# Two transformer layers on one chip: folding and weight loads of layer 1 and of feed-forward 0 moved into earlier stages

## What was changed

- Attention 0: each value product is emitted one chunk later; the last one of a tile follows the weighing of the next tile. The background work of the last chunk follows the weighing. Five buffers for transposed weights instead of four.
- `xnT` and the ternary weights of feed-forward 0 share one tile `big`. From tile 17 on, when the first half of `xnT` is read no more, w1 is loaded over it.
- Feed-forward 0 and 1: x is loaded four tiles ahead (was three), before the biases; the maximum of h is taken in four parts; quantization of x is emitted after the next tile's first chunk; the background work of a tile is spread 1, 1, 0, 2 over its chunks (was 1 each).
- Folding of layer 1 is done by `fold1`, one step for each tile of feed-forward 0 (a load, a cast, 8 matmuls of 32 columns or 2 of 512, an eviction on ScalarE, a store), and goes through DRAM; its setup only loads the results.
- Ternary weights of feed-forward 1 are loaded during attention 1, from tile 16 on.

The diff, cut to its core:

```diff
@@ build
+            big = self.sb("big", [128, 32768], BF16, ph)
+            w8 = big[:].bitcast(F8)
+            w1q = w8[:, 0:32768].rearrange("p (c h) -> p c h", c=8)
+            w2q = w8[:, 32768:65536].rearrange("p (c h) -> p c h", c=32)
+            w1_rdy = self.l0_attn(big, w1q)
+            self.ffn(0, (w1q, w2q, w1_rdy, None))
@@ l0_attn
-            xnT = sb("xnT", [128, NB, 8, 512], BF16)
+            xnT = big[:, 0:NB * 4096].rearrange("p (b c k) -> p b c k", b=NB, c=8)
...
+                def load_w1(c):
+                    w1_rdy.append(put("sy", lambda e: e.dma_start(
+                        out=w1q[:, :, c * 1024:c * 1024 + 1024].bitcast(U8),
+                        in_=d["wq1_0"].rearrange("p (c h) -> p c h", c=8)
+                        [:, :, c * 1024:c * 1024 + 1024]),
+                        [zT_free[HALF - 1]] + self.tern_rdy[0, 0], "w1c%d" % c, 16))
+                def weigh_next(i):
+                    weigh(i)
+                    background(later[0])
+                    later[0] = 0
...
                     if c == NC - 1:
                         zT_free[i] = mm
-                    background(CW * c + CW - lo)
+                        later[0] += CW * c + CW - lo
+                    else:
+                        background(CW * c + CW - lo)
...
                 for i in range(NT):
                     if i + 2 < NT:
                         form_z(i + 2)
+                    if i > HALF and i % 2 and len(w1_rdy) < 4:
+                        load_w1(len(w1_rdy))
                     mm = None
+                    left = []
                     for c in range(first(i), NC):
                         if i + 1 < NT and c >= first(i + 1):
                             scores(i + 1, c)
+                        left.append(c)
+                        if len(left) > 1:
+                            mm = product(i, left.pop(0))
+                    if i + 1 < NT:
+                        weigh_next(i + 1)
+                    for c in left:
                         mm = product(i, c)
-                    if i + 1 < NT:
-                        weigh(i + 1)
                     finish_tile(i, mm)
@@ layer1
+            wqa_rdy = put("sy", lambda e: e.dma_start(out=wqa[:], in_=d["wqa"]), (),
+                          "w1c0", 16)
+            woa_rdy = put("sy", lambda e: e.dma_start(
+                out=woa[:], in_=d["woa"].rearrange("c p n -> p c n")), (), "lb", 16)
...
-            w1_rdy = [put("sy", lambda e, c=c: e.dma_start(
-                out=w1q[:, :, c * 1024:c * 1024 + 1024].bitcast(U8),
...
-                for c in range(4)]
-            w2_rdy = put("sy", lambda e: e.dma_start(
...
-            self.barrier_q()
-            wph.close()
...
+                    if i >= NT // 2 and i % 2 == 0:
+                        load_ternary((i - NT // 2) // 2)
@@ fold1 (new; one step per yield)
+        for m in range(len(items) + 1):
+            if m > 0:
+                matmuls(m - 1, cast)
+            if m < len(items):
+                cast = put("s", lambda e: e.activation(
+                    out=wb[:], in_=fst[:], func=AF.Copy, bias=0.0, scale=1.0),
+                    [ld[m], wfree[0]], "s")
+                if m + 1 < len(items):
+                    load(m + 1, cast)
+            yield
@@ ffn
-        NX = 5
+        NX = 6
...
+            def h_max(t, c):
+                put("v", lambda e: e.tensor_reduce(
+                    out=st[t % 4][:, 16 + c:17 + c], in_=h[:, c * 1024:c * 1024 + 1024],
+                    axis=AX.X, op=ALU.max, apply_absolute_value=True), [gelus[t, c]])
+            def quant_h(t):
                 s, k = st[t % 4], t % 2
+                for c in (2, 3):
+                    h_max(t, c)
+                me.vdrain()
                 put("v", lambda e: e.tensor_reduce(
-                    out=s[:, 10:11], in_=h[:], axis=AX.X, op=ALU.max,
-                    apply_absolute_value=True), [gel])
+                    out=s[:, 10:11], in_=s[:, 16:20], axis=AX.X, op=ALU.max))
...
-            for t in range(3):
+            for t in range(min(4, NT)):
                 load_x(t)
+            if L == 0:
...
+                for dest, name in ((gar, "gam0"), (ber, "bet0"), (b1r, "b1_0"),
+                                   (b2r, "b2_0")):
+                    brd[name] = put("sy", lambda e, dest=dest, name=name: e.dma_start(
+                        out=dest[:], in_=d[name].partition_broadcast(128)), (), "lb", 16)
...
             for t in range(NT + 2):
                 for c in range(4):
                     if t < NT:
-                        gel = ffn1_chunk(t, c)
-                    for _ in range(-(-32 // NT)):
-                        if bg is not None:
-                            next(bg, None)
-                    if c == 0 and t >= 2:
-                        rstd = epilogue(t - 2)
+                        ffn1_chunk(t, c)
+                    if c == 0:
+                        if rdy is not None:
+                            quant_x(t + 1, rdy)
+                        rdy = None
+                        if t >= 2:
+                            rstd = epilogue(t - 2)
                     if c == 1 and t + 2 < NT:
                         rdy = front(t + 2)
+                    if c >= 2 and t < NT:
+                        h_max(t, c - 2)
                     if c == 2 and t >= 2:
                         finish_tile(t - 2, rstd)
+                    if bg is not None:
+                        for _ in range((1, 1, 0, 2)[c] * -(-32 // NT)):
+                            next(bg, None)
                 if t >= 1 and t - 1 < NT:
                     ffn2(t - 1)
+                if bg is not None and t >= 2:
+                    spare[0] = t % 2
+                    next(bf, None)
                 if t < NT:
-                    quant_h(t, gel)
-                if t + 2 < NT:
-                    quant_x(t + 2, rdy)
-                if t + 3 < NT:
-                    load_x(t + 3)
+                    quant_h(t)
+                if t + 4 < NT:
+                    load_x(t + 4)
```

More of the change, by code:

```diff
@@ L60, in __init__ @@
                     "wq%d_%d" % (k, L), [128, 8 * HID], U8).ap()
+        d["wqa"] = nc.dram_tensor("wqa", [128, 8, 256], BF16).ap()
+        d["woa"] = nc.dram_tensor("woa", [2, 128, D], BF16).ap()
         d["out"] = nc.dram_tensor("out", [T, D], F32, kind=eo).ap()
@@ L81, in __init__ @@
         self.sw = [sb("sw%d" % k, [128, 4], F32) for k in range(2)]
+        self.tern_rdy = {}
         self.q = {k: [] for k in ("sy", "v", "s", "t", "g")}
@@ L127, in build @@
         self.setup_consts()
[L128 to L131, removed]
+        with contextlib.ExitStack() as ph:
+            big = self.sb("big", [128, 32768], BF16, ph)
[4 more added lines that the diff above has]
+            self.ffn(0, (w1q, w2q, w1_rdy, None))
         if "l1" in self.phases:
@@ L176, in setup_consts, with l0_attn @@
         self.barrier()
-    def l0_attn(self):
+    def l0_attn(self, big, w1q):
         me, d, put = self, self.d, self.put
@@ L321, in l0_attn @@
                 pp = [sb("pp%d" % k, [128, T], BF16, ph) for k in range(2)]
-                pT = [sb("pT%d" % k, [128, CW // 128, 128], BF16, ph) for k in range(4)]
+                pT = [sb("pT%d" % k, [128, CW // 128, 128], BF16, ph) for k in range(5)]
                 zb = [sb("zb%d" % k, [128, D], BF16, ph) for k in range(2)]
@@ L347, in l0_attn @@
                 z_rdy, zb_free, zT_free = {}, {}, {}
[L348 removed]
+                pp_free, pT_free, pT_rdy = {}, [None] * 5, {}
                 den_rdy, dn_free, fa_free = {}, {}, {}
@@ L352, in l0_attn @@
                 pT_n = [0]
+                later = [0]
+                w1_rdy = []
+                HALF = min(16, NT)
+                def load_w1(c):
[8 more added lines that the diff above has]
+                    later[0] = 0
                 def first(i):
@@ L427, in weigh @@
                         row = pp[p][:, lo:CW * c + CW]
-                        n = pT_n[0] % 4
+                        n = pT_n[0] % 5
                         pT_n[0] += 1
@@ L507, in l0_attn @@
                     scores(0, c)
-                weigh(0)
+                weigh_next(0)
                 if NT > 1:
@@ L523, in l0_attn @@
                     pass
+                while len(w1_rdy) < 4:
+                    load_w1(len(w1_rdy))
                 self.barrier_q()
+                return w1_rdy
     def layer1(self):
@@ L557, in layer1 @@
             half = self.neghalf
[L558 to L568, removed]
+            wsm = sbi("wsm", [128, 2, 8, 64], F32)
             put("v", lambda e: e.memset(kT2[:], 0.0))
@@ L605, in layer1 @@
                 in_=wsm[:, 0].rearrange("p c (g l) -> p c g l", g=2)), [sml, c0])
[L606 to L656, removed]
@@ L667, in layer1, with load_ternary @@
-            wph.close()
+            smc = put("v", lambda e: e.tensor_copy(out=wvd[:], in_=wsm[:, 1]), (), "v")
+            w1_rdy, w2_rdy = [], []
```

(122 more changed lines are left out.)

31 lines of the change are left out of this document (14 added, 17 removed), and 4 rows, old and new, of the table kind.

## The program it belongs to

```python
# layer 0, attention: one head, upper triangle kept (scores == 0 -> masked)
xn = layernorm(x); q, k, v = split(xn @ W)
s = triu(q @ k.T / 32); x = x + layernorm(softmax(where(s == 0, -9e15, s)) @ v)
# layer 0, feed-forward: ternary weights, activations rounded to 8 bits by row maximum
y = layernorm(layernorm(x)) * gamma + beta
h = gelu(qlinear(y, w1, b1)); x = x + layernorm(qlinear(h, w2, b2))
# layer 1, attention: 8 heads, 2 latent key/value groups of 32, causal
# scores use (wq @ wk_up) and wk_down, the output uses (wv_up @ wo) and wv_down
# layer 1, feed-forward: as in layer 0, without biases, gamma and beta
```

## The kernel as it stood

| what | us |
|---|---|
| median of 3 timed runs | 4350.27 (4317.23 to 4360.84) |
| profiled execution: its own time, span of its slowest core | 4315.78, 4314.3 |
| TensorE busy in the span | 3524.9 (82%) |
| VectorE, ScalarE, GpSimd busy | 2541.5, 1582.5, 897.6 |

### Profiler output for the unedited kernel

How to read it: one execution, slowest core, us unless ns; L and a number is a source line. 1 busy time by engine, 2 the same in 40 slices (tenths; PEclk the granted TensorE clock), 3 DMA queues, 4 the chain that set the end, 5 groups by cost and what they waited for, 6 DMA issues and landing times.

```text
span 4314.3 us, 51830 instructions; the slowest of 8 cores (4282.1 to 4314.3 us)
## 1 busy us (share of the span) xinstructions
PE 3524.9 (82%) x16088; PEld 1550.7 (36%) x16088; DVE 2541.5 (59%) x3120; ACT 1582.5 (37%) x2210; POOL 897.6 (21%) x1111
## 2 busy tenths in 40 slices
PE   5978788774588988988923778889999699999998
PEld 2433333321233333433411333334443244444443
DVE  3423233322577777777644668888895366666664
ACT  3234543442122433223411346666678211111111
POOL 1101011113233322322212433222121111111111
PEclk9989899887799999999966889999999899999999
DMA  8656666655555555555553321111100233333332
GB/s 232 120 141 166 166 172 167 168 160 157 168 139 127 153 145 150 136 137 149 153 154 110 91 75 63 56 54 52 32 31 22 52 88 88 88 88 85 87 88 57
DMA packets 632492, 492.74 MB, mean 114 GB/s; under 512 B 528032, under 2 KB 552608, under 8 KB 631840
## 3 DMA queue, kind: packets, MB, share of 16 engines
q1 hardware_dynamic: 576928, 338.40, 31.4%
q10 hardware_dynamic: 55296, 151.02, 12.1%
HBM read 276.86 MB, written 83.89 MB: 84 GB/s over the span
## 4 chain that ended last, share of the span: by engine, by line
PE 44%; DVE 16%; DMA 12%; ACT 7%; issue 7%; SPq 6%; POOL 4%; DVEq 3%; ACTq 2%; POOLq 0%
PE psS L1308 11%; PE psP L1363 6%; PE psO L1363 6%; PE psS L820 4%; PE psP L924 4%; PE psS L387 4%; DVE st L1332 3%; SPq L1353 3%; DVE a_mx L829 3%; DMA xt<-xres 3%; DVEq L1104 3%; PE psO L904 2%; DMA a_onT<-a_on 2%; DVE h L1345 2%; DVE hq L1349 2%
## 5 line engine op out<-in xcount | busy, mean ns | idle before, releaser
L829 DVE TENSOR_REDUCE a_mx<-psS 128x1 f32<-128x1024 f32 (+3 forms) x536 | 632.9, 1203 | 153.9 <-PE psS L820 107.5
L1308 PE MATMUL psS<-w1q,xqT 128*128 128x512 fp8e4 x2048 | 488.7, 399 | 182.2 <-DVE h L1318 114.8
L912 ACT ACTIVATE a_pT<-psO 128x512 bf16<-128x512 f32 x704 | 401.0, 600 | 227.5 <-PE psO L904 203.9
L1308 PE MATMUL psS<-a_w1q,xqT 128*128 128x512 fp8e4 x2048 | 450.7, 381 | 34.4 <-DMA xqT<-xq 28.7
L1325 ACT ACTIVATE h<-psS,st 128x1024 f32<-128x1024 f32 x128 | 142.8, 1116 | 717.5 <-PE psS L1308 674.3
L820 PE MATMUL psS<-a_kTm,a_qz 128*128 128x512 bf16 (+3 forms) x1152 | 334.5, 373 | 64.0 <-DVE a_mx L829 49.1
L1332 DVE TENSOR_REDUCE st<-h 128x1 f32<-128x4096 f32 x64 | 282.8, 4419 | 169.8 <-ACT h L1325 103.0
L1323 ACT ACTIVATE h<-h 128x1024 f32<-128x1024 f32 x128 | 135.5, 1058 | 672.5 <-DVE h L1318 650.7
L1308 PEld LDWEIGHTS psS<-w1q,xqT 128*128 128x128 bf16 x2048 | 205.5, 102 | 460.9 <-issue 249.6
L924 PE MATMUL psP<-a_pT,a_vz 128*128 128x512 bf16 x1056 | 325.7, 388 | 0.1
L1308 PEld LDWEIGHTS psS<-a_w1q,xqT 128*128 128x128 bf16 x2048 | 201.3, 98 | 279.2 <-issue 40.3
(11 more groups left out here) (201 smaller groups left out, 5090.0 us busy)
## 6 DMA issues: line engine op xcount, KB each, us to landing
b_stg<-w1T ACTq DMA_DIRECT2D x64, 512.0 KB, 4.5
b_stg<-w2T ACTq DMA_DIRECT2D x64, 512.0 KB, 4.4
xt<-xres SPq DMA_DIRECT2D x64, 512.0 KB, 4.0
stg<-w1T ACTq DMA_DIRECT2D x64, 512.0 KB, 4.5
stg<-w2T ACTq DMA_DIRECT2D x64, 512.0 KB, 4.0
b_xt<-x SPq DMA_DIRECT2D x32, 512.0 KB, 5.1
b_xr<-x SPq DMA_DIRECT2D x32, 512.0 KB, 4.3
xres<-b_yz SPq DMA_DIRECT2D x32, 512.0 KB, 3.3
```

Of the source, the lines that this page charges most:

```text
L829: pair_free[k] = [put("v", lambda e: e.tensor_reduce(out=dst, in_=view(ps), axis=AX.X, op=ALU.max), [mm, mx_free.get(i - 2)], "v")]
L912: st_free[n] = put("s", lambda e, g=g, n=n: e.activation(out=pT[p][:, g * 512:g * 512 + 512], in_=stp[n], func=AF.Exp, bias=0.0, scale=1.0 ...
L1308: mm = put("t", lambda e, half_=half_, dc=dc: e.matmul(ps[:, half_ * 512:half_ * 512 + 512], xqT[k][:, dc, :], w1q[:, dc, c * 1024 + half_ ...
```

## A guess before measuring

It took idle TensorE time as the gain in three stages, VectorE's program order setting feed-forward 0's period, and matmul behind matmul bounding the last stage. 85 + 70 + 46 + 15 - 5 = 211 us off 4350: 4140 us, range 4055 to 4235.

## Measured

Faster: a run takes 3.8% less time than it did.

The changed kernel takes 4179.08 us (median of 4 runs, 4171.73 to 4188.57) against 4355.56 us of the kernel before, run beside it (median of 4, 4317.23 to 4388.22): ratio 0.9624, 95% interval 0.9556 to 0.9693. The profiled execution took 4174.65 us, with a span of 4172.9 us.

The account below looks back on a forecast made before the run.

Parts of the forecast that it names:

- Attention 0: Attention of layer 0: one more chunk of scores before the value product and background work not delaying ScalarE's factors save 70 us.
- Starts: Layer 1's setup loses its 46 us from awaited weight load to x; the start of feed-forward 0 loses 15 us.
- Feed-forward 0: Layer 0's feed-forward: earlier x and a four-part maximum cut the 33.5 us period to 30 to 31, about 85 us.
- Loads inside attention 1: Weights loaded inside layer 1 attention give back about 5 us.
- Feed-forward 1: Last feed-forward layer: its chain of waits is matmul behind matmul, so it keeps its length.
- The slower case: Feed-forward 0's period stretches to 38 us (+140) and attention gains nothing: about 4430 us; chance of slower 0.03.

## Review

### Why the prediction held in its range, and which of its terms did not

The time forecast was 4140 us, between 4055 and 4235; the kernel took 4179 us. By the traces the span fell by 143 us where the sum said 211. That the time is only 39 us off is in part luck: the sum was taken off a median of 4350 us, and the traced execution of the kernel before took 4315.78 us. From there the sum gives 4105 us, and the traced execution after took 4174.65. Of the terms, attention 0 and the start of feed-forward 0 were sized right, the setup gained some more than forecast, the last stage gained where nothing was forecast, and two terms were far off: feed-forward 0 gained 65 us less, and attention 1 gave back 30 us more.

**Main cause.** The largest part of the gain lies in attention 0: 830.5 to 757.3 us, 73 us. Moving the rounding work on ScalarE behind the weighing carries most of it: with that alone put back, attention 0 took 814.3 us, 57 us more. (The weighing is the step in which VectorE multiplies a tile's softmax weights by factors, which ScalarE makes with one exponential of 0.30 us.) Putting the value products back to their old place alone cost 18 us (775.0). ScalarE works its list in order. Before, rounding items stood ahead of that exponential: in a tile of the profiled core it began 0.99 us after the last of two, and VectorE had stood 5.71 us by then. VectorE waited 118 us in all for the factors, what follows them was late, and ScalarE then waited 157 us for the normalization that depends on it. With the rounding behind the exponential, ScalarE rounds in the time in which VectorE and GpSimd work, and the waits are 16 and 63 us; with the rounding alone put back they were 128 and 161.

Not all of the 73 us is waiting that went: 52 are idle time of TensorE, and 21 are the same matmuls done sooner, at a granted clock of 0.91 and not 0.88 (mean of the stage). The prediction had no such term.

The second part is the setup of layer 1: 120.8 to 67.7 us, 53 us less, because the folding and the weight loads stand there no more; attention 1, which the weight loads moved into, gave 35 back. Smaller are feed-forward 0 with its start and tail (20.3, 15.8 and 4.1 us) and feed-forward 1 (10.6 us).

**Attention 0, forecast 70 us: 73 measured.** The size was right, the reason half wrong, and so the size was in part luck: the prediction took half of the 139 us that TensorE waits for transposed weights, and named the extra chunk of scores ahead of the product first and the background work second; the runs give 18 and 57 us. Those 139 us fell to 14, but 65 us of waiting for ScalarE came up at the scores. The row named only the last link of the wait. An earlier link was on ScalarE, two engines back.

**Starts, forecast 46 and 15 us: 53 and 16 measured.** Reading the stretch from the first awaited weight load to the first awaited row of x in the chain of waits gave the setup nearly whole. That the broadcasts of the biases would take over as the limit at the start of feed-forward 0 was right: they are the piece of the chain there now, 20.5 us.

**Feed-forward 0, forecast 85 us: 20 measured, 24 with its tail.** The mechanism was right: VectorE's waits for x and for the last gelu, 59 and 63 us before, are gone. This step failed in its size, in two places. The period before was read from one pair of tiles, 33.5 us, in the second rounding pass over w1 (the rounding of layer 1's weights, on ScalarE, goes over each matrix twice: for a sum, then to round), one of the slower stretches; the mean of the 31 intervals was 32.7 us. That is 25 us of the 85. And the period after, forecast as 30 to 31 us, holds in calm tiles (29.7 to 30.7) but not where the fold (the folding of layer 1's weights, now spread over the tiles of feed-forward 0) runs beside that second pass over w1: eight intervals took 285 us, and the mean of the 31 was 32.0. The prediction priced the fold by its matmuls and by ScalarE's order, not by its 16 loads of 512 KB, nor by the new place of two rounding items, right ahead of the transpose of h. With the rounding spread evenly again feed-forward 0 took 980.7 us, 33 us less; with the fold begun later, out of that pass, 999.4 us, for part of the stall then came in the pass over w2. Either alone hardly stalls these tiles; together they do. Without the stall the mean is 31.0 us, with two pairs of intervals of 33 and 39 us in it, at the end of a rounding pass over each weight matrix, which the prediction did not price either.

**Loads inside attention 1, forecast 5 us back: 35 measured.** The prediction showed no row for the 5 us. The DMA engines were busy for only 0.17 of most of that stage before, and the bytes do fit: with the loads issued in the middle of a tile, the stage takes 1053.5 us, 4 us over the kernel before. In the change they are issued 1.2 to 1.5 us before the transpose of the attention output, which TensorE needs, and it takes 8 us and more in place of 4.2. Five loads cost 33 us in the intervals of their tiles.

**Feed-forward 1, forecast to keep its length: 10.6 us less.** The prediction counted the maximum in four parts for feed-forward 0 alone. By the rows it shortens the ends of this stage too: the first matmul with w2 comes 32.9 us after the first with w1 (38.0 before, median of the cores), and ahead of the last tile's product with w2 TensorE waits 1.6 us (4.9 before, for the transpose). No run undid it alone. The middle of the stage is matmul behind matmul at 27.6 us per tile in both.

**The slower case** of the prediction, a feed-forward period of 38 us from VectorE's new order, did not come; the intervals of 35 to 46 us that did come on single tiles had other causes, the stalled transposes and the ends of the rounding passes.

### What to carry to other kernels

Where an engine that works in order does background work, put that work behind the small operation on which other engines wait, and into the time in which that engine would wait for them. A wait of TensorE names only the last link; follow it back through the waits of the other engines before crediting a fix. Read a period as the mean over a stage, not from one pair of tiles. A low DMA share does not make a load free: what counts is what it stands beside, so keep large loads well away from a transfer that the critical engine awaits (12 us and more sufficed here, 1.2 to 1.5 us did not).

### What was not expected of the hardware

- A DMA transpose of h, 6.9 us to landing as a rule, took up to 28.4 us on the profiled core, and its issue on SyncE 12 to 15 us in place of 4.9, when four transfers of another queue, two of them 512 KB loads, started within 3.2 us around it. With the same four spread over 5.0 us it landed after 8.2 us.
- Without the fold's two transfers, or with one of the two rounding items behind the last chunk moved to an earlier chunk, the same eight tiles took 259 and 257 us against 285.
- A store of 64 KB in 1024 pieces of 64 B was no dearer to its neighbours than one in 128 pieces of 512 B, though it landed later itself (6.4 and 4.1 us in the median): 285.3 and 281.9 us for the same eight tiles, whose range over the cores was 272 to 300 us.
- The more TensorE waited in attention 0 for transposed weights, the longer the same value products took: 420 ns on average with 139 us of such waits, 400 with 54 (the products' place undone), 387 with 14.
